# End of the second attention: last block in halves, values in two banks, another order around the projection

### Which function is being tuned?

```python
x = _rmsnorm(group_x, scale1) * (1 + sc_msa) + sh_msa
q, k, v = split(x.reshape(B * nw, 128, D) @ W_qkv + b_qkv)      # then rope on q and k
attn = softmax(einsum('bqhd,bkhd->bhqk', q, k) / sqrt(16))
o = einsum('bhqk,bkhd->bqhd', attn, v).reshape(B, L, D) @ W_out + b_out
x = res + g_msa * o
h = _rmsnorm(x, scale2) * (1 + sc_mlp) + sh_mlp
return x + g_mlp * (gelu(h @ W_ff1 + b_ff1) @ W_ff2 + b_ff2)
```

### What does the change do?

On TensorE the last block's transposes run in two halves, each waiting for its own half of the exponential. Its value sums go to bank 0 instead of 6. The tokens of block 1 come ahead of the values of block 2, and the first o_turn1 directly behind the values of block 3. Columns 10 and 11 of the modulation come behind the first scores; columns 4 to 6 come behind the second projection, and 7 to 9 replace the three zero matmuls behind the first transposes of the MLP's norm. Three zero matmuls stand ahead of the second projection and two behind it, in the place of three ahead of the MLP. VectorE copies heads 0 to 3 of the last block and ScalarE heads 4 to 7 (before, the other way round). VectorE adds the second half's residual ahead of the first half's xn, and reads the time modulation behind the first softmax. GpSimd's keys of block 1 wait for the second rope. ScalarE loads the Gelu table behind both oT copies.

```diff
--- before.py
+++ after.py
@@ -220,10 +220,11 @@
 
         def turned1(w, j):
 
-            return ("pT1", w + 1) if w < 2 else ("pT1_dve", 1) if w == 2 else (("pT1", 3), ("pT1_dve", 2))[j]
-
-
-        TURN1, TOKEN1 = (2, 2, 1, 2), (7, 7, 1, 7)
+            return ("pT1", w + 1) if w < 2 else ("pT1_dve", 1) if w == 2 else (("pT1_dve", 2), ("pT1", 3))[j]
+
+
+        TURN1, VALUE1, TOKEN1 = (2, 2, 1, 2), (6, 6, 6, 0), (7, 7, 1, 7)
+        O_TURN1, O_PROJ1 = (2, 1), (3, 7)
 
         def tile_cols(i):
             return slice(i * P, (i + 1) * P)
@@ -263,7 +264,7 @@
 
 
         QH_BANK = (2, 3, 6, 7)
-        MOD_BANK = (4, 3)
+        MOD_BANK = (4, 6)
         OUT0 = (1, 1)
         TURN0 = (2, 0, 2, 0)
         SELF0, MODT_BANK = 7, 5
@@ -421,17 +422,19 @@
                     last = pe.transpose(bank(SELF0)[:, tile_cols(i)], sfbT[:, tile_cols(i)], ident)
                 last.then_inc(sem("self_mm"), 1)
 
-            def modulations(part):
+            def modulations(part, cols=None):
 
                 k = (MOD_BANK[0], MODT_BANK, MOD_BANK[1])[part]
-                claim(eng, k, *(("modc", 1), ("modt", 1), ("modc", 2))[part])
+                if part < 2 or cols[0] == 4:
+                    claim(eng, k, *(("modc", 1), ("modt", 1), ("modc", 2))[part])
                 eng.wait_ge(sem("ld_wm"), 16)
                 eng.wait_ge(sem("silu_c"), 1)
-                for j in (range(4), range(10, 12), range(4, 10))[part]:
+                for j in (range(4), range(10, 12), cols)[part]:
                     lhs, rhs, at = ((W("wcol1"), silu_c[:, :], j) if j < 4 else
                                     (W("wcol2"), W("cond"), j - 4) if j < 10 else (W("wt1"), W("cond"), j - 10))
                     last = mm(bank(k)[:, j:j + 1], lhs[:, tile_cols(at)], rhs)
-                last.then_inc(sem("modt_mm" if part == 1 else "mod_mm"), 1)
+                if part < 2 or cols[-1] == 9:
+                    last.then_inc(sem("modt_mm" if part == 1 else "mod_mm"), 1)
 
             def gates():
                 claim(eng, 3, "gate", 1)
@@ -490,7 +493,10 @@
             def mlp(n, w_up):
                 m = 3 if n else 1
                 norm_turn(m, 0)
-                keep_warm(5, 3)
+                if n:
+                    keep_warm(5, 3)
+                else:
+                    modulations(2, range(7, 10))
                 for k in range(8):
                     b, c = k // 4, k % 4
                     if k == 2:
@@ -550,7 +556,6 @@
             l1_qkT(0)
             queries_and_keys(1, 1)
             values(1, 1)
-            modulations(1)
 
             def l1_scores(w):
                 claim(eng, 2 * (1 - w % 2), "sub1", w + 1)
@@ -567,20 +572,25 @@
             def l1_turn(w):
                 for j in range(2):
                     claim(eng, 2 * TURN1[w] + j, *turned1(w, j))
-                eng.wait_ge(sem("exp1"), w + 1)
+                if w < NT - 1:
+                    eng.wait_ge(sem("exp1"), w + 1)
                 for h in range(H1):
+                    if w == NT - 1 and h % HQ == 0:
+                        eng.wait_ge(sem("exp1"), w + 1 + h // HQ)
                     last = pe.transpose(PP[TURN1[w]][:, h // 4, tile_cols(h % 4)], p1[:, w % 2, h, :], ident)
+                    if h == HQ - 1:
+                        last.then_inc(sem("p1_tr_a"), 1)
                 last.then_inc(sem("p1_tr"), 1)
 
             def l1_values(w):
-                claim(eng, 6, "os1", w + 1)
+                claim(eng, VALUE1[w], "os1", w + 1)
                 for j in range(2):
                     eng.wait_ge(sem(turned1(w, j)[0]), turned1(w, j)[1])
                 eng.wait_ge(sem("vv"), w // NB + 1)
                 eng.wait_ge(sem("ones_v"), 2)
                 for h in range(H1):
                     g = h % 4
-                    last = mm(bank(6)[PAD * g:PAD * g + PAD, tile_cols(h // 4)], v1[:, w, h, :], pT1[:, w % 2, h, :])
+                    last = mm(bank(VALUE1[w])[PAD * g:PAD * g + PAD, tile_cols(h // 4)], v1[:, w, h, :], pT1[:, w % 2, h, :])
                 last.then_inc(sem("pv1_mm"), 1)
 
             def l1_tokens(w):
@@ -590,14 +600,16 @@
                     last = pe.transpose(bank(TOKEN1[w])[:, tile_cols(j)], os1[:, w % 2, j, :], ident)
                 last.then_inc(sem("ot1_mm"), 1)
 
-            def o_turn1(b, k):
+            def o_turn1(b):
+                k = O_TURN1[b]
                 claim(eng, k, "oT", b + 1)
                 eng.wait_ge(sem("otok1"), NB * (b + 1))
                 for wt in range(NB):
                     last = pe.transpose(bank(k)[:, tile_cols(wt)], otok[:, b * NB + wt, :], ident)
                 last.then_inc(sem("oT_mm"), 1)
 
-            def o_proj1(b, k):
+            def o_proj1(b):
+                k = O_PROJ1[b]
                 claim(eng, k, "xr", b + 1)
                 eng.wait_ge(sem("oT"), b + 1)
                 eng.wait_ge(sem("gated_w"), 1)
@@ -605,25 +617,31 @@
                     last = mm(bank(k)[:, tile_cols(wt)], oT[:, tile_cols(b * NB + wt)], wout1g[:, :])
                 last.then_inc(sem("proj_mm"), 1)
 
-            for k in range(NT + 5):
-                if k < NT:
-                    l1_scores(k)
-                if k == 0:
-                    l1_qkT(1)
-                if 0 <= k - 2 < NT:
-                    l1_turn(k - 2)
-                if 0 <= k - 3 < NT:
-                    l1_values(k - 3)
-                if k == NT + 2:
-                    o_turn1(0, 0)
-                if 0 <= k - 4 < NT:
-                    l1_tokens(k - 4)
-                if k == NT + 3:
-                    o_proj1(0, 2)
-            o_turn1(1, 1)
-            modulations(2)
-            o_proj1(1, 7)
+            l1_scores(0)
+            modulations(1)
+            l1_qkT(1)
+            l1_scores(1)
+            l1_scores(2)
+            l1_turn(0)
+            l1_scores(3)
+            l1_turn(1)
+            l1_values(0)
+            l1_turn(2)
+            l1_values(1)
+            l1_tokens(0)
+            l1_turn(3)
+            l1_tokens(1)
+            l1_values(2)
+            l1_values(3)
+            o_turn1(0)
+            l1_tokens(2)
+            l1_tokens(3)
+            o_proj1(0)
+            o_turn1(1)
             keep_warm(4, 3)
+            o_proj1(1)
+            keep_warm(4, 2)
+            modulations(2, range(4, 7))
             mlp(0, W("wff1_1"))
 
 
@@ -931,32 +949,33 @@
                 w = k
                 if w < NT:
                     eng.wait_ge(sem("sub1"), w + 1)
-                    act.activation(p1[:, w % 2, :, :], p1[:, w % 2, :, :], ACT.Exp, scale=float(D1) ** -0.5)\
-                       .then_inc(sem("exp1"), 1)
+                    for hs in (slice(0, H1),) if w < NT - 1 else (slice(0, HQ), slice(HQ, H1)):
+                        act.activation(p1[:, w % 2, hs, :], p1[:, w % 2, hs, :], ACT.Exp, scale=float(D1) ** -0.5)\
+                           .then_inc(sem("exp1"), 1)
                 w = k - 1
                 if 0 <= w < NT and w != 2:
                     eng.wait_ge(sem("p1_tr"), w + 1)
                     if w >= 2:
                         eng.wait_ge(sem("pv1_mm"), w - 1)
-                    n = H1 if w < 2 else HQ
-                    act.copy(pT1[:, w % 2, 0:n, :].rearrange("p h q -> p (h q)"),
-                             PP[TURN1[w]][:, :, :].rearrange("p a q -> p (a q)")[:, 0:n * P]).then_inc(sem("pT1"), 1)
+                    n = 0 if w < 2 else HQ
+                    act.copy(pT1[:, w % 2, n:H1, :].rearrange("p h q -> p (h q)"),
+                             PP[TURN1[w]][:, :, :].rearrange("p a q -> p (a q)")[:, n * P:H1 * P]).then_inc(sem("pT1"), 1)
                 w = k - 2
                 if 0 <= w < NT:
                     eng.wait_ge(sem("pv1_mm"), w + 1)
                     if w >= 2:
                         eng.wait_ge(sem("ot1_mm"), w - 1)
-                    act.copy(os1[:, w % 2, :, :].rearrange("p a q -> p (a q)"), bank(6)[:, 0:2 * P])\
+                    act.copy(os1[:, w % 2, :, :].rearrange("p a q -> p (a q)"), bank(VALUE1[w])[:, 0:2 * P])\
                        .then_inc(sem("os1"), 1)
 
-            def oT_evac1(b, k):
+            def oT_evac1(b):
+                k = O_TURN1[b]
                 eng.wait_ge(sem("oT_mm"), b + 1)
                 ident_act(oT[:, half(b)], bank(k)[:, 0:TG], W("bv1")).then_inc(sem("oT"), 1)
 
-            oT_evac1(0, 0)
-
+            oT_evac1(0)
+            oT_evac1(1)
             act.activation(table[:, 0:1], ones[:, 0:1], ACT.Gelu_apprx_tanh)
-            oT_evac1(1, 1)
             mlp_act(0, W("bff1_1"))
 
 
@@ -1110,6 +1129,8 @@
             def l1_keys(w):
 
                 eng.wait_ge(sem("kT1"), w // NB + 1)
+                if w == 1:
+                    eng.wait_ge(sem("rope"), 2)
                 if w >= 2:
                     eng.wait_ge(sem("s1_mm"), w - 1)
                 tt(kbB[:, w % 2, :, :], kT1[:, tile_cols(w)].unsqueeze(1).to_broadcast([P, HQ, P]),
@@ -1476,7 +1497,6 @@
```

(24 more changed lines are left out.)

### What does the profiler show before the change?

How to read it: one execution, slowest core, us unless ns; L and a number is a source line. 1 busy time by engine, 2 the same in 40 slices (tenths; PEclk the granted TensorE clock), 3 DMA queues, 4 the chain that set the end, 5 groups by cost and what they waited for, 6 DMA issues and landing times.

```text
span 131.2 us, 2733 instructions; the slowest of 8 cores (129.5 to 131.2 us)
## 1 busy us (share of the span) xinstructions
PE 119.9 (91%) x1009; PEld 84.2 (64%) x1009; DVE 90.8 (69%) x249; ACT 60.7 (46%) x125; POOL 38.9 (30%) x77
## 2 busy tenths in 40 slices
PE   6997999999889799899998998899899999986892
PEld 2245889997656356667795484479674577764381
DVE  0379699987989999766788689562585978504322
ACT  4219015644885768573741300192126047486150
POOL 1053146852027599402712200440410111100110
PEclk9999999999999999999999999999999999999999
DMA  2999999910000000000000000000000000000000
GB/s 52 230 226 333 316 253 335 329 44 0 0 7 0 0 0 0 0 5 0 2 0 0 2 5 0 0 0 0 0 5 0 0 5 0 5 0 5 0 0 20
DMA packets 2536, 7.15 MB, mean 55 GB/s; under 512 B 236, under 2 KB 1500, under 8 KB 2268
## 3 DMA queue, kind: packets, MB, share of 16 engines
q1 hardware_dynamic: 2380, 6.72, 17.6%
q10 hardware_dynamic: 144, 0.27, 0.7%
HBM read 6.92 MB, written 0.07 MB: 53 GB/s over the span
## 4 chain that ended last, share of the span: by engine, by line
PE 68%; DVE 17%; ACT 5%; issue 4%; DMA 3%; POOL 1%; POOLq 0%; DVEq 0%
PE pp L306 58%; DVE window L1168 4%; DMA wf_sb<-wf 3%; DVE early L1168 3%; PE pp L478 2%; PE pp L385 2%; PE pp L572 1%; DVE early L1532 1%; DVE xn L1174 1%; DVE bsum L1168 1%; ACT early L826 1%; POOL rstd L1012 1%; ACT early L903 1%; PE pp L511 1%; DVE mx L1484 1%
## 5 line engine op out<-in xcount | busy, mean ns | idle before, releaser
L306 PE MATMUL pp<-zeros 128*128 128x512 bf16 (+1 forms) x89 | 22.9, 403 | 1.5 <-POOL zeros L1014 1.0
L1012 POOL TENSOR_TENSOR rstd<-var,mhalf 128x2 f32<-128x2 f32 (+1 forms) x11 | 7.7, 701 | 47.3 <-DVE var L1174 47.3
L826 ACT ACTIVATE hT<-pp,shf,scl 128x256 f32<-128x256 f32 (+1 forms) x11 | 6.1, 555 | 25.9 <-PE pp L478 25.9
L306 PEld LDWEIGHTS pp<-zeros 128*128 128x128 bf16 (+1 forms) x89 | 8.3, 102 | 8.6 <-issue 2.8
L1594 DVE TENSOR_REDUCE nm<-pp 128x1 f32<-128x512 f32 x16 | 10.1, 683 | 3.0 <-PE pp L306 3.0
L990 ACT ACTIVATE window<-pp 128x512 f32<-128x512 f32 x16 | 8.5, 598 | 4.7 <-PE pp L306 4.7
L306 PE MATMUL pp<-hT,w_sb 128*128 128x256 f32 (+1 forms) x48 | 9.9, 353 | 0.0
L306 PE MATMUL pp<-kT,early 32*128 32x128 f32 (+1 forms) x80 | 8.9, 355 | 0.1
L306 PEld LDWEIGHTS pp<-hT,w_sb 128*128 128x128 f32 x48 | 7.5, 190 | 2.3 <-ACT hT L826 1.8
L306 PE MATMUL pp<-early,qT 128*128 128x512 f32 x16 | 7.7, 602 | 0.7 <-ACT early L903 0.7
L892 ACT ACTIVATE gT<-pp,w_sb 128x256 f32<-128x256 f32 x16 | 7.1, 473 | 1.6 <-PE pp L306 1.6
(11 more groups left out here) (230 smaller groups left out, 262.3 us busy)
## 6 DMA issues: line engine op xcount, KB each, us to landing
wm_sb<-wm SPq DMA_DIRECT2D x1, 1290.0 KB, 11.2
w_sb<-w SPq DMA_DIRECT2D x1, 1078.5 KB, 17.8
rw_sb<-rows SPq DMA_DIRECT2D x1, 832.0 KB, 13.4
w_sb<-w SPq DMA_DIRECT2D x1, 790.5 KB, 14.9
early<-adj SPq DMA_DIRECT2D x2, 384.0 KB
w_sb<-w SPq DMA_DIRECT2D x1, 706.0 KB, 18.7
w_sb<-w SPq DMA_DIRECT2D x1, 311.0 KB, 6.3
xT<-xt ACTq DMA_DIRECT2D x1, 266.0 KB, 4.0
```

Of the source, the lines that this page charges most:

```text
L306: return pe.matmul(o, l, r, start=start, stop=stop)
L826: return act.activation(o, i, ACT.Identity, bias=bias, scale=scale)
L1012: return pool.tensor_tensor(o, a, b, op)
```

### What were the times without the change?

| | before |
|---|---|
| median of 3 runs | 132.53 us (132.31 to 132.85) |
| profiled execution: its time | 133.06 us |
| its span on the slowest core (core 3) | 131.2 us |
| spans of the 8 cores | 129.5 to 131.2 us |
| TensorE matmul busy | 119.9 us (91% of the span) |
| VectorE busy | 90.8 us (69%) |
| ScalarE busy | 60.7 us (46%) |
| GpSimd busy | 38.9 us (30%) |
| granted TensorE clock, all cores | 1.000 |
| chain that ended last: PE, DVE, ACT | 68%, 17%, 5% |

### What was expected?

TensorE was taken to bound the changed stretch and the MLP. Norm's transposes -0.3 us and a small gap -0.1 us sum to -0.4 us, taking 132.53 to 132.1 us, range 131.5 to 132.7.

### Faster or slower?

Run time went down by 0.81%.

| | before | after |
|---|---|---|
| median | 132.61 us (4 runs, 132.31 to 132.85) | 131.52 us (4 runs, 131.48 to 131.59) |
| ratio | | 0.9919, 95% interval 0.9903 to 0.9936 |
| span on the slowest core | 131.2 us | 129.7 us |
| TensorE, VectorE, ScalarE busy | 119.9, 90.8, 60.7 us | 119.6, 89.1, 60.8 us |
| chain: PE, DVE, ACT | 68%, 17%, 5% | 77%, 13%, 3% |

The kernel is 0.8% faster, about 1.1 us. The time is inside the stated range, but by 0.02 us only, at its fast end, and the forecast gain of 0.4 us is less than half of the measured one.

The account below looks back on a forecast made before the run.

Parts of the forecast that it names:

- The step that failed: Closing sum: norm's transposes 0.3 us earlier plus 0.1 us from a gap, 0.4 us carried through a TensorE-bound MLP to 132.1 us.
- small gap: At the second half's xn, which gains about 0.5 us: this removes a further gap of 0.1 us.
- The front of the attention: Ahead of the last block: nothing gained, the last exponential still starts at 52.95 us, as keys await ScalarE's 1.48 us masking.
- transposes that TensorE reaches no sooner: Ahead of ScalarE's masking of the second half's keys: no earlier start, as two modulation columns merely change place.
- The halving: Last block's exponential in halves: its transposes start about 0.5 us earlier, half of 1.06 us.
- The separate bank: Last values run without waiting for the previous evacuation; the first projection then begins near 57.4 instead of 57.91 us.
- The columns and the zero matmuls: Between attention output's and norm's transposes: 2.74 us by sum, against 2.90 before; norm's transposes start near 61.2 instead of 61.51 us.
- The feared loss: Five zero matmuls (1.35 us) and second addition delay the norm's transposes 0.5 us; kernel takes 133.0 us; slower given 0.10.
- ScalarE's load of the Gelu table: On ScalarE: the load moves behind both evacuations and still ends before the next ScalarE work.

### Why the gain was more than twice the forecast

**The main cause.** The change made the kernel 1.1 us faster (132.61 to 131.52 us) because three independent savings add up on one path: 0.64 us at the attention's end (the last exponential in halves, the last value sums in a bank of their own, the tokens of block 1 earlier), 0.32 us from the order around the second projection (six modulation columns out of its way, the second residual addition ahead of the first xn) and 0.11 us ahead of the softmax. The path is the second half's residual addition, its norm, VectorE's string of small parameter operations, and the MLP's first residual addition. Each saving was built alone. At the second half's xn they move it by 0.63, 0.32 and 0.10 us, together 1.05 us, and with all of them it moves by 1.07 us. They still add up 33 us further on, at the transposes of a later norm: 0.63, 0.32 and 0.11 us, together 1.06 of 1.08 us. At the end of the span the three alone keep 0.58, 0.28 and 0.05 us, together 0.91 us of 1.07 us. So almost all of the missing 0.16 us arises in the last 35 us, at whose end the cores of one run differ by up to 0.20 us. What makes it was not settled.

**The step that failed.** The time of 131.52 us lies inside the stated range of 131.5 to 132.7 us, but only just, and that is in part luck, as the gain came by another path. The step that failed is the last one of the prediction: the sum was taken as -0.3 us for the start of the norm's transposes and -0.1 us for a small gap, "carried through a TensorE-bound MLP". The prediction had itself said that the second half's xn (the normed values) gains about 0.5 us, and then let only 0.1 us of it count. Its 0.5 us was too small as well: this xn gained 1.07 us, so even on the right path the forecast would have been half of the gain. Two runs show that this path carried the time. With only the order around the projection changed, the first half's normed copy came 0.06 us later, the second half's xn 0.32 us earlier, and the kernel was 0.28 us faster. With only four small VectorE operations moved behind a later wait, and TensorE's order untouched, it was 0.28 us faster too. The chain of waits names TensorE there, where its instructions follow one another without idle time (one piece of 6.22 us from 64.02 us on). The sign of the other engine was that VectorE's first residual addition of the MLP (68.98 us) started directly behind its own previous operation, 0.08 us after that one's start, with no wait noted. Its input was there earlier: with the four small operations out of the way it started 0.48 us sooner.

**The front of the attention** was forecast at nothing, and gave 0.11 us at the last exponential. The reason given held in the main: the keys' masking on ScalarE still sets the later scores. But the step "transposes that TensorE reaches no sooner" did not hold. These transposes had waited for VectorE's last addition of the second rope, which took 1.12 us before and takes 0.69 us now that GpSimd's keys start behind it. The weight load of the transposes shows it, before and after:

```profile
42.78 0.42 PEld L511 LDWEIGHTS pp<-w_sb,window 128*128 128x128 f32 x4 [0.82 <-DVE window L1168]
```

```profile
42.17 0.50 PEld L517 LDWEIGHTS pp<-w_sb,window 128*128 128x128 f32 x4
```

Which of the three edits ahead of the softmax gives how much of the 0.11 us was not tried. The Trainium skill (SBUF — State Buffer, "SBUF: two separate sides") says that a VectorE operation with two SBUF inputs and a GpSimd operation that reads SBUF exclude each other, and that the one that starts second waits. The traces agree: 0.43 us of the rope's addition vanished with the overlap.

**The halving** was forecast at 0.5 us, as half of the exponential of 1.06 us. With the exponential whole again the changed kernel lost 0.43 us. The two halves together take 1.15 us. So the term was right within 0.1 us. The Trainium skill (Perfetto Trace Analysis, Optimizing Scalar/DVE Operations) says that, where ScalarE is not saturated but makes another engine wait, breaking up an instruction may let the work be done sooner. The traces agree: ScalarE was busy for 46% of the span, and TensorE's transposes no longer wait for the whole exponential.

**The separate bank** for the last block's value sums was named in the prediction and not given a size of its own; the last transposes of the attention's output were put 0.5 us earlier in all. They ended 0.75 us earlier: 0.11 us from the front and 0.64 us from the attention's end, where the bank, the halving and the new place of the tokens of block 1 work together. With the last block's value sums alone put back into bank 6 the changed kernel lost 0.53 us, nearly all of it a wait of TensorE (0.49 us) for ScalarE's copy. The Trainium skill (Perfetto Trace Analysis, Optimizing Tensor Performance) has the rule to rotate independent groups of matmuls through PSUM banks, so that the copy of one group overlaps the matmuls of the next. The trace agrees.

**The columns and the zero matmuls.** From the end of the attention output's transposes to the start of the norm's the prediction had 2.6 us (58.6 to 61.2 us), out of 2.74 us of matmuls. Measured are 2.29 us. The three zero matmuls ran while ScalarE copied the turned output, and the projection started at their end (58.53 us). The matmuls' sizes were right: their rows sum to 2.80 us (0.81, 0.68, 0.59 and 0.72 us for three columns). What was mis-sized is the overlap of neighbouring rows. The prediction took some 0.4 us off for the kernel before and 0.14 us for the kernel after, while the rows overlap by 0.63 us before (2.90 us by sum in 2.27 us) and by 0.51 us after. So the stretch kept its length, and the norm's transposes start 0.72 us earlier, nearly the whole 0.75 us by which the attention ends earlier, against 0.3 us forecast. Even that 0.3 us was counted from 61.51 us, where the chain view hands over; by their own row the transposes started at 61.35 us before. The second half's residual addition came 1.35 us earlier, against about 1.0 us forecast: 0.75 us from the earlier transposes and 0.60 us because six columns no longer stand ahead of the projection.

**The feared loss** of 0.5 us, by which zero matmuls and the second addition hold back the first norm, is there in kind: with the projection's order changed alone, the first xn starts 0.14 us later and the norm's transposes 0.03 us later. It cost nothing, as the first half was not on the path that sets the end. The granted clock was 0.999 or 1.000 on all cores in the profiled executions before and after, so no part of the gain is the clock's. What the zero matmuls are worth was not tried.

**ScalarE's load of the Gelu table** took 1.28 us, moved behind both copies (58.45 to 59.73 us) and ended ahead of ScalarE's next work at 60.66 us, as forecast.

### What carries over to other kernels?

When a chain view names the densest engine, look on every other engine at the rows just ahead of each hand-over: an operation that starts directly behind its own predecessor, and later than its input allows, belongs to a chain of its own. What shifts that chain is worth its shift until the other engine binds: here 0.28 us of the 0.48 us that the four moved operations freed. Follow both halves of a tiled norm through to the next meeting point before choosing which one carries the sum. Give the last group of matmuls a PSUM bank of its own where no other work hides the copy out of the shared one, and when filler work is moved out of a wait, remove the wait too.

### What was not expected of the hardware?

- Where GpSimd and VectorE met on float32 operations of 128x512 with two SBUF inputs, only the one that started second was slowed. VectorE's rope addition took 1.12 us when it started during a GpSimd product, which itself kept its 1.04 us (the second of the two products in the row at 39.64 us; the first took 1.55 us), and 0.69 us without one. A GpSimd product that started 0.04 us behind such a VectorE operation took 1.55 us in place of 1.04 us, while VectorE's kept its 0.69 us. The timelines before and after:

```profile
39.60 0.69 DVE L1168 TENSOR_TENSOR early<-kT,w_sb 128x512 f32<-128x512 f32 x1 [0.55 <-ACT kT L898]
39.64 2.54 POOL L1012 TENSOR_TENSOR early<-kT,w_sb 128x512 f32<-128x512 f32 x2 [2.68 <-ACT kT L898]
41.61 1.12 DVE L1168 TENSOR_TENSOR window<-window 128x512 f32<-128x512 f32 x1
```

```profile
39.22 1.55 POOL L1031 TENSOR_TENSOR early<-kT,w_sb 128x512 f32<-128x512 f32 x1 [2.68 <-ACT kT L916]
41.19 0.69 DVE L1189 TENSOR_TENSOR window<-window 128x512 f32<-128x512 f32 x1
42.03 1.04 POOL L1031 TENSOR_TENSOR early<-kT,w_sb 128x512 f32<-128x512 f32 x1 [1.26 <-DVE window L1189]
```

- A table load of ScalarE took 1.28 us and the next activation began 0.01 us behind it, in both kernels (load and activation at 57.83 and 59.12 us before, 58.45 and 59.74 us after).
- Halving an exponential of 128x1024 costs 0.09 us in all: 1.06 us whole, 1.15 us in two.
